# Four transformer layers: the residual restarted by TensorE, layer-norm roots split over GpSimd and ScalarE

**Trace summary.** One profiled execution on the slowest core, in us unless ns is written; L12 is line 12 of the kernel. 1 busy time (PEld: TensorE's weight loads), 2 busy tenths in 40 slices (PEclk: granted clock), 3 DMA queues, 4 the chain that ended last, 5 costly groups with the idle time before them and its releaser, 6 DMA issues.

```text
span 127.1 us, 2337 instructions; the slowest of 8 cores (126.5 to 127.1 us)
## 1 busy us (share of the span) xinstructions
PE 115.7 (91%) x755; PEld 82.4 (65%) x763; DVE 85.8 (67%) x353; ACT 72.2 (57%) x155; POOL 35.0 (28%) x63
## 2 busy tenths in 40 slices
PE   5999999789999999979998899989997999999992
PEld 1573848458655677847787587758676768656662
DVE  6665596879973486876777865776597584543560
ACT  5413599868999905455445262538045515977520
POOL 7946700490029208230400331040304040000000
DMA  3889998960012100000000000000000000012201
GB/s 64 178 185 307 294 334 175 267 253 6 0 52 87 34 0 0 3 0 5 0 0 0 0 0 5 0 0 0 3 0 5 0 0 0 0 29 75 69 0 41
DMA packets 3456, 7.85 MB, mean 62 GB/s; under 512 B 722, under 2 KB 2290, under 8 KB 2932
## 3 DMA queue, kind: packets, MB, share of 16 engines
q1 hardware_dynamic: 3298, 7.63, 21.3%
q10 hardware_dynamic: 146, 0.07, 0.2%
HBM read 6.52 MB, written 0.13 MB: 52 GB/s over the span
## 4 chain that ended last, share of the span: by engine, by line
PE 62%; DVE 18%; ACT 9%; issue 5%; POOL 3%; ACTq 0%; DVEq 0%
PE PS L1287 9%; PE PS L1275 9%; DVE mom L772 4%; PE PS L1472 4%; PE PS L1144 4%; PE PS L1098 4%; PE PS L1465 3%; POOL rt L479 3%; ACT Hd L604 3%; PE PS L1117 2%; DVE Xn L807 2%; PE PS L1405 2%; DVE Cen L787 2%; PE PS L1428 2%; DVE var L786 2%
## 5 line engine op out<-in xcount | busy, mean ns | idle before, releaser
L479 POOL TENSOR_TENSOR rt<-var,power 128x2 f32<-128x2 f32 x28 | 19.1, 696 | 58.4 <-DVE var L786 44.0
L604 ACT ACTIVATE Hd<-PS,moev 128x512 f32<-128x512 f32 x32 | 19.9, 694 | 5.0 <-PE PS L1275 3.2
L964 DVE SCALAR_TENSOR_TENSOR Tmp<-PS,moev,Wb 128x256 f32<-128x256 f32 x14 | 6.8, 482 | 11.6 <-PE PS L1287 8.2
L1287 PE MATMUL PS<-Hd,w2m 128*64 128x256 f32 x112 | 14.3, 388 | 0.3 <-ACT Hd L604 0.2
L1098 PE MATMUL PS<-warm 128*128 128x512 bf16 x35 | 11.5, 436 | 2.0 <-DVE warm L707 1.5
L772 DVE BATCH_NORM_STATS2 mom<-PS 128x6 f32<-128x128 f32 x24 | 7.1, 296 | 7.0 <-PE PS L1472 4.1
L1275 PE MATMUL PS<-SA,w1h 128*128 128x512 f32 x28 | 11.7, 417 | 0.0
L1287 PEld LDWEIGHTS PS<-Hd,w2m 128*64 128x64 f32 x112 | 7.3, 136 | 6.0 <-ACT Hd L604 3.3
L1275 PE MATMUL PS<-SA,w1l 128*128 128x512 f32 x28 | 11.1, 396 | 0.0
L1144 PE MATMUL PS<-ident,Xn 128*128 128x128 f32 x20 | 6.5, 325 | 3.0 <-DVE Xn L807 2.6
L532 ACT COPY XT<-PS 128x128 f32<-128x128 f32 x9 | 2.4, 265 | 11.6 <-PE PS L1144 11.6
(11 more groups left out here) (242 smaller groups left out, 263.2 us busy)
## 6 DMA issues: line engine op xcount, KB each, us to landing
w1r<-in_w1e SPq DMA_DIRECT2D x2, 1024.0 KB, 13.7
w2m<-in_w2e SPq DMA_DIRECT2D x2, 512.0 KB, 14.4
bd<-in_bd SPq DMA_DIRECT2D x1, 1024.0 KB, 12.1
f<-in_f SPq DMA_DIRECT2D x1, 1024.0 KB, 14.5
Wb<-CTx SPq DMA_DIRECT2D x16, 64.0 KB
wa<-in_wa SPq DMA_DIRECT2D x1, 386.5 KB, 4.0
f<-in_f SPq DMA_DIRECT2D x1, 256.0 KB, 13.7
rows<-in_rows SPq DMA_DIRECT2D x1, 256.0 KB, 16.1
```

The costliest lines, as they stand in the source:

```text
L479: gp.tensor_tensor(rt[:, slot, c], var[:, slot, c], power[:, c], ALU.pow).then_inc(done[j], 1)
L604: ac.activation(Hd[:, i % HBUFS, c, :], up_bank(e, c), ACT.Gelu if m == 0 else ACT.Relu, bias=b1a[:, m, e, c:c + 1]).then_inc(up_read, 1)
L964: ve.scalar_tensor_tensor(dst, down_slot(e), b2c[:, m, e:e + 1], Wb[:, e, :], ALU.add, ALU.mult).then_inc(down_read, 1)
L1287: ins = te.matmul(down_slot(e)[s * D:(s + 1) * D, :], w2m[m][:, e, c * D:(c + 1) * D], Hd[:, i % HBUFS, c, s * S:(s + 1) * S], start=(c == ...
```

**Timings so far.**

| | before |
|---|---|
| median of 3 runs | 128.86 us |
| the profiled execution's own time | 128.87 us |
| its span, slowest core | 127.1 us (cores: 126.5 to 127.1) |
| granted TensorE clock | 1.000 on every core |
| busy | PE 115.7, DVE 85.8, ACT 72.2, POOL 35.0 us |
| chain that ended last | PE 62%, DVE 18%, ACT 9%, issue 5%, POOL 3% |
| group L479, POOL, `rt` | 28 instructions, 696 ns each, 19.1 us |

**Task.**

```python
def _linear_attn(x, Wq, Wk, Wv, Wo, bo):
    q = softmax(split(x @ Wq) * scale, axis=-1)     # over the 8 numbers of a head
    k = softmax(split(x @ Wk) * scale, axis=-2)     # over the tokens
    v = split(x @ Wv)
    context = einsum('bhnd,bhne->bhde', k, v)
    out = einsum('bhnd,bhde->bhne', q, context)
    return merge(out) @ Wo + bo

for i in range(4):
    h = layernorm(x, ln1_g[i], ln1_b[i])
    x = x + _linear_attn(h, Wq[i], Wk[i], Wv[i], Wo[i], bo[i])
    h = layernorm(x, ln2_g[i], ln2_b[i])
    x = x + (gelu(h @ W1[i] + b1[i]) @ W2[i] + b2[i])
```

**Patch.**

- **Residual.** VectorE writes no `Xb` any more, except for the one that GpSimd makes before layer 0. TensorE restarts the sum in PSUM from the centred tile: `Cen` times the identity, then the bias row times the identity. The mean that `Cen` lacks is constant over a token's 64 numbers, so that the later layer norms don't see it; VectorE sums the means in `means`, and TensorE adds them in the last layer, together with `H`. x now lies in the same two PSUM banks through all the layers.
- **Query copies.** Turned query tile 0 is copied by VectorE and tile 1 by ScalarE (before: the other way round).
- **Keys' constant.** The product of the key weights with the norm's bias is constant over the tokens, and softmax over the tokens cancels it: its matmul of 256 columns is left out. The value's constant moves ahead of both turns, and the warm-up matmuls ahead of layer 0 are left out.
- **Roots.** In the second half of each layer both tiles' roots are taken together by ScalarE as exp(-0.5 ln(v)); the moments of both tiles come first. In the first half of layers 1 to 3 GpSimd takes tile 0 and ScalarE tile 1. ScalarE also takes the roots ahead of layer 0 and behind layer 3, with table sets loaded by hand.
- **Second half.** VectorE copies both turned tiles, and the rising matmuls come as tile 0 of chunk 0, both tiles of chunk 1, tile 1 of chunk 0.

The core of the diff (renamed semaphores and declarations left out):

```diff
+            if n < LN_L1:
+                return PS[:, j, 0:P]
+            second = (n - LN_L1) % 2
...
-            reciprocal_root(1, guarded2, 2, root2)
-            reciprocal_root(0, guarded, 4, root)
             pool.wait_ge(u_ready, 1)
             gp.tensor_tensor(cols(Xb[:, :]), cols(U[:, :]), row(rows1[:, 0, 0, :], NG), ALU.add).then_inc(xb_ready, 1)
-            for n in range(5, 5 + 2 * LAYERS):
-                reciprocal_root(0, guarded, n, root)
+            for l in range(1, LAYERS):
+                pool.wait_ge(guarded[0], 3 + l)
+                gp.tensor_tensor(rt[:, 0, 0:NS], var[:, 0, 0:NS], power[:, 0:NS], ALU.pow).then_inc(root[0], 1)
...
+            def root_of(n, js, again=False):
+                g = slice(NS * js[0], NS * (js[-1] + 1))
+                for j in js:
+                    act.wait_ge(moments[j], measured(n) + 1)
+                slot = 1 if again else 0
+                ac.activation(logv[:, slot, g], mom[:, g, 2], ACT.Ln, scale=(1 + EPS if again else 1) / D,
+                              bias=tiny[:, slot:slot + 1]).then_inc(log_ready, 1)
+                logs.append(n)
+                act.wait_ge(log_ready, len(logs))
+                ins = ac.activation(rt[:, slot, g], logv[:, slot, g], ACT.Exp, scale=-0.5)
+                ins.then_inc((root2 if again else root)[js[0]], 1)
...
-            def keep(n, src, ready):
-                for j in range(NJ):
+            def keep(n, src, ready, root_first=False, again=False):
+                for j in range(NJ):
+                    if root_first:
+                        root_of(n, [j], again)
...
+            ac.preload_act_table_set(LOG_AND_EXP)
+            keep(LN_L1, back_ps, h_kept, root_first=True, again=True)
             act.wait_ge(l1_in, L1_DMAS * 16)
+            RISES = 3
             for l in range(LAYERS):
+                if l:
+                    root_of(ln_first(l), [1])
                 turned_out(ln_first(l))
+                if l == 0:
+                    root_of(LN_L1, [0, 1])
                 act.wait_ge(kshift_ready, l + 1)
                 for j in range(NJ):
...
-                act.wait_ge(qt_made[0], l + 1)
-                ac.copy(tile(Qf, 0), qt_ps(0)).then_inc(qt_read[0], 1)
+                act.wait_ge(qt_made[1], l + 1)
+                ac.copy(tile(Qf, 1), qt_ps(1)).then_inc(qt_read[1], 1)
+                root_of(ln_second(l), [0, 1])
                 ac.preload_act_table(ACT.Gelu)
-                turned_out(ln_second(l))
                 act.wait_ge(ff_b1_ready, l + 1)
                 for j in range(NJ):
                     for c in range(HC):
-                        act.wait_ge(fup_made, (l * NJ + j) * HC + c + 1)
-                        ac.activation(Hd[:, j, c, 0:W].rearrange("p (s t) -> p s t", s=NS), fup_ps(j, c), ACT.Gelu,
+                        act.wait_ge(fup_made, RISES * l + ((1, 2), (3, 2))[j][c])
+                        ac.activation(Hd[:, j, c, 0:W].rearrange("p (s t) -> p s t", s=NS), fup_ps(c, [j]), ACT.Gelu,
                                       bias=lvecs[:, l, 4 + c:5 + c]).then_inc(fup_read, 1)
-                if l < LAYERS - 1:
-                    ac.preload_act_table(ACT.Exp)
-            keep(("moe", 1), fdown_ps, [h1_ready] * NJ)
+                ac.preload_act_table_set(LOG_AND_EXP)
+            keep(("moe", 1), x_ps, [h1_ready] * NJ, root_first=True)
             turned_h_out(1)
             operand_out(1)
+            ac.preload_act_table(ACT.Tanh)
             experts(1)
             act.wait_ge(back_made[0], 2)
...
+                if together:
+                    for j in range(NJ):
+                        spread_of(j)
+                for j in range(NJ):
+                    if not together:
+                        spread_of(j)
                     centre(j)
                     if between and j < NJ - 1:
...
+            def roots_at(n, j):
+                by_pool = measured(("moe", 0)) + 1
+                if n == LN_L1:
+                    return by_pool + 1
+                layer = LAYERS if isinstance(n, tuple) else (n - LN_L1) // 2
+                if j:
+                    return by_pool + layer
+                return by_pool + 2 * layer + 1 + (n == ln_second(layer))
+            def norm(n, j, dst, done, again=None, together=False):
                 dve.wait_ge(centred[j], measured(n) + 1)
+                if by_scalar(n, j):
+                    slot, both = 0 if again is None else 1, together or (n == LN_L1 and again is None)
+                    made = (root if again is None else root2)[0 if both else j]
+                    dve.wait_ge(made, again or roots_at(n, 0 if both else j))
+                    r = rt[:, slot, NS * j:NS * (j + 1)]
+                    ve.tensor_tensor(cols(tile(dst, j)), cols(tile(Cen, j)), wide(r, NS), ALU.mult).then_inc(done, 1)
+                    return
                 if again is None:
-                    dve.wait_ge(root[j], measured(n) + 1)
+                    dve.wait_ge(root[j], roots_at(n, j) if n in ALL_FIRST else measured(n) + 1)
...
                 if l:
                     n = ln_first(l)
-                    measure(n, [fdown_ps(j) for j in range(NJ)], EPS, fdown_made, l, between=residual(fdown_ps, l, 0))
+                    measure(n, [x_ps(j) for j in range(NJ)], EPS, fdown_made, l)
                     norm(n, 0, Xn, normed[0])
-                    residual(fdown_ps, l, 0)(1)
                     norm(n, 1, Xn, normed[1])
+                    step(ve.tensor_tensor(means[:, :], means[:, :], mom[:, :, 1], ALU.add))
...
-                dve.wait_ge(qt_made[1], l + 1)
-                ve.tensor_copy(tile(Qf, 1), qt_ps(1)).then_inc(qt_read[1], 1)
+                dve.wait_ge(qt_made[0], l + 1)
+                ve.tensor_copy(tile(Qf, 0), qt_ps(0)).then_inc(qt_read[0], 1)
                 n = ln_second(l)
-                measure(n, [att_ps(j) for j in range(NJ)], EPS, att_made, l + 1)
+                measure(n, [x_ps(j) for j in range(NJ)], EPS, att_made, l + 1, together=True)
                 dve.wait_ge(ff_b1_made, l + 1)
                 ve.tensor_tensor(lvecs[:, l, 4:4 + HC], ff_b1_ps, lvecs[:, l, 4:4 + HC],
                                  ALU.add).then_inc(ff_b1_ready, 1)
-                norm(n, 0, Xn, normed[0])
-                for j in range(NJ):
-                    residual(att_ps, l, 1)(j)
-                norm(n, 1, Xn, normed[1])
+                for j in range(NJ):
+                    norm(n, j, Xn, normed[j], together=True)
+                dve.wait_ge(xt_made[0], n + 1)
+                ve.tensor_copy(tile(XT, 0), turned(0, n)).then_inc(xt_read[0], 1)
                 turned_out(n)
+                if l == 0:
+                    step(ve.tensor_copy(means[:, :], mom[:, :, 1]))
+                elif l < LAYERS - 1:
+                    step(ve.tensor_tensor(means[:, :], means[:, :], mom[:, :, 1], ALU.add))
+                else:
+                    ve.tensor_tensor(means[:, :], means[:, :], mom[:, :, 1], ALU.add).then_inc(means_ready, 1)
+                step.settle()
                 for e in range(l * E // LAYERS, (l + 1) * E // LAYERS):
                     split_weights(e)
-            measure(("moe", 1), [fdown_ps(j) for j in range(NJ)], EPS, fdown_made, LAYERS)
+            measure(("moe", 1), [x_ps(j) for j in range(NJ)], EPS, fdown_made, LAYERS)
             operand(1)
             experts(1)
             dve.wait_ge(back_made[1], 2)
...
+            def restart(n, j):
+                pe.wait_ge(centred[j], measured(n) + 1)
+                te.matmul(x_ps(j), ident[:, :], tile(Cen, j), start=True, stop=False)
+            def bias_row(l, which, j):
+                te.matmul(x_ps(j), ident[:, :], row(rows1[:, l, which, :], NS), start=False, stop=False)
...
             for l in range(LAYERS):
                 n = ln_first(l)
-                if l == 0:
-                    keep_warm(WARM_LAYERS, PS[:, 3, :])
-                te.matmul(k_ps, bd1[:, l, 1, :], both(ln1_b[:, l, :]), start=True, stop=False)
                 te.matmul(q_ps, ln1_b[:, l, :], both(bd1[:, l, 0, :]), start=True, stop=False)
                 if l == 0:
                     for j in range(NJ):
                         pe.wait_ge(h_kept[j], 1)
-                turn_tile(n, 0)
                 te.matmul(v_ps, ln1_b[:, l, :], both(bd1[:, l, 2, :]), start=True, stop=False)
-                turn_tile(n, 1)
+                for j in range(NJ):
+                    turn_tile(n, j)
                 pe.wait_ge(bd1_g_ready, l + 1)
                 def keys(j):
-                    return te.matmul(k_ps[:, j * P:(j + 1) * P], bd1_g[:, l, 1, :], tile(XT, j), start=False,
-                                     stop=j > 0)
+                    return te.matmul(k_ps[:, j * P:(j + 1) * P], bd1_g[:, l, 1, :], tile(XT, j), start=True, stop=True)
                 def rows_of(dst, w, j):
                     return te.matmul(dst[:, j * P:(j + 1) * P], tile(XT, j), bd1_g[:, l, w, :], start=False, stop=j > 0)
...
```

(131 more changed lines are left out.)

10 lines of the change are left out of this document (3 added, 7 removed).

**Estimate beforehand.** No engine's total was taken to bound the layers, so each was priced by its path: 128.86 - 0.6 - 0.2 + 0.3 - 0.15 = about 128.2 us, set at 128.1 for the keys' constant, range 127.2 to 129.2.

**After the run.** The changed kernel takes 126.87 us, the median of four runs, where the kernel before took 128.86. One of the four runs, at 138.82 us, was in a slow state (granted clock 0.83 to 0.86 on one die) and is left out of the ratio; the other three took 126.59 to 126.92 us. The profiled span went from 127.1 to 124.9 us, at a granted TensorE clock of 0.998 to 1.000 on the cores.

The account below looks back on a forecast made before the run.

Parts of the forecast that it names:

- Second half forecast as even: Second half of layers 0 to 2: earlier roots against a later first turn and later second GELU, taken as no change.
- the first turn comes later, the second slightly earlier: Second half: both tiles' restart and bias row stand before the first turn; 0.71 us of such matmuls stood between the turns.
- the longer middle rise delays the second GELU: Second half: the longer middle rise makes the second GELU later; no size of its own, counted in an even half.
- Roots of the first halves: First halves, layers 1 to 3: keys' maximum 0.4 to 0.5 us earlier; net gain about 0.2 each, 0.6 in all.
- 0.2 to 0.3 given back in the middle: Middle of the first half: extra identity matmuls on TensorE ahead of the mixing matmul cost 0.2 to 0.3 us.
- The 0.1 us that I took off for the keys' constant: Left-out keys' constant matmul, unpriced in the sum: forecast set at 128.1 us, a little under about 128.2.
- the 0.21 that I took for any small activation: First half, tile 1's root on ScalarE: a small activation takes 0.21 us, so logarithm and exponential end near 62.55.
- Layer 0: First half of layer 0, whose roots were four powers in a row: a gain of about 0.2 us.
- Layer 3: Second half of layer 3: `H` matmuls move behind the centring, two for means precede the falling matmuls; loss of 0.3 us.
- Behind the layers: Norm behind layer 3: a gain of about 0.15 us, with the table loads just hidden.
- the table load: ScalarE's table loads behind layer 3 were taken as just hidden; one not hidden was part of the 129.4 us case.

**Why the prediction was wrong.**

The forecast was 128.1 us, 0.76 under before, with a range of 127.2 to 129.2; measured were 126.87. The direction was right and the size was not. In this part a half is measured from the start of its own moments to the start of the next ones.

**The cause of the measured gain.** 1.6 of the 2.0 us come from the order and the PSUM banks of the rising matmuls. Before, the last of them (tile 1, chunk 1) reused the banks of the first, so TensorE waited for the end of the first GELU, ran that rise, and only then began the falling matmuls, 0.95 us after the GELU began. In the new order both tiles' chunk 1 share two banks that no GELU has read yet, the wait is gone, and the falling matmuls begin 0.55 us after the GELU began. Two runs show it from both sides: with only this wait put back into the changed kernel it takes 128.47 us, 1.60 more; with only the rises regrouped in the kernel before, without any other part of the change, it takes 127.14 us, 1.64 less than the 128.78 of the kernel before on the same chip, with 0.41 to 0.43 us less in each of the four second halves. In the traces the eight halves became 2.19 us shorter, and the wait alone accounts for 1.61 to 1.69 of it.

**Second half forecast as even: the step that failed.** I said that the first turn comes later, the second slightly earlier, and "the longer middle rise delays the second GELU", and so put the change of this half at nothing. The gain from the dropped wait was no term of the sum at all: it measured 0.40 us in each of the four layers. The first turn came as said: 1.72 us from the moments before, 1.76 after. The second tile gained more than "slightly": the copy of its turned tile starts 2.28 us from the moments instead of 2.78, and because TensorE no longer has the late second turn ahead of the first rise, the first GELU starts at 3.01 us instead of 3.27. With the second halves' roots back on GpSimd that start is 3.31, so the joint roots on ScalarE carry it. The longer middle rise delayed the second GELU by only 0.06 us: it starts 0.43 us behind the first instead of 0.37. And the wait that the diff takes out was not followed, though the chain of the kernel before goes straight through it (first GELU, last rise, falling matmuls). Without it the 12 records of all rises take 1.22 us together and end about when the first GELU does. The halves of layers 1 and 2 went from 5.36 and 5.37 us to 4.70: 0.26 up to the first GELU, 0.40 between it and the falling matmuls.

**Roots of the first halves: right in size, with two terms missing that partly cancel.** Forecast 0.4 to 0.5 us earlier for the keys' maximum, with 0.2 to 0.3 given back in the middle, so about 0.2 a layer. The maximum comes 0.36 us earlier, the middle takes 0.18 longer, and the half is 0.18 us shorter. With the second root back on GpSimd the half was 8.48 us against 8.12 after and 8.30 before, which is the same split. But the 0.18 is not the price of the restart matmuls alone, as I had it. They delay the matrix that ScalarE makes behind the mixing matmul by 0.31 us, just over my 0.2 to 0.3, and the exchange of the query copies, which I had not priced, gives back 0.13; in layer 0, where nothing is restarted in the middle, the matmul with the queries comes 3.88 us behind the maximum instead of 4.01. The 0.1 us that I took off for the keys' constant did not show either: with the second root back on GpSimd the maximum comes 3.86 us behind the moments, and 3.85 before. ScalarE's logarithm took 0.29 us and not the 0.21 that I took for any small activation.

**Layer 0: mis-sized.** Forecast 0.2 us, measured 0.05 in the first half, and even that does not come from the roots: the maximum comes 4.06 us behind the moments instead of 3.99, and the middle takes 0.12 less. ScalarE makes a root and copies a tile of `H`, twice over, and TensorE waits for the second copy before the value's constant, which now stands ahead of both turns:

```profile
48.41 0.25 ACT L665 COPY H<-PS 128x128 f32<-128x128 f32 x1
...
48.80 0.67 PE L1461 MATMUL PS<-bd,ln_b 128*128 128x256 f32 x2 [0.77 <-ACT H L665]
...
49.31 0.38 PE L1205 MATMUL PS<-ident,Xn 128*128 128x128 f32 x2
```

**Layer 3: right in size by two errors.** Forecast a loss of 0.3 us, measured 0.23. But the `H` and mean matmuls cost 0.90 us, not 0.3: without them the half is 4.70 us long instead of 5.60. The rest of the change, which shortened this half by 0.66 and 0.67 us in layers 1 and 2, paid 0.67 of it.

**Behind the layers: nothing instead of 0.15 us.** The normed tile starts 1.45 us behind the moments instead of 1.50, but TensorE is still in its row of warm-up matmuls, and turns `H` 2.63 us after the moments in both kernels. Nor was the table load hidden here: it ends at 100.43 us, 0.50 behind the end of tile 0's moments (99.93), and the logarithm waits for it.

```profile
99.15 1.28 ACT L718 ACT_TABLE_LOAD   x1
...
100.44 0.30 ACT L548 ACTIVATE logv<-mom,tiny 128x2 f32<-128x2 f32 x1
...
102.26 0.38 PE L1308 MATMUL PS<-ident,H 128*128 128x128 f32 x2
```

**What stays of the rest.** All of the change but the dropped wait is worth 0.3 us of the time net (128.47 us with the wait put back, against 128.78 for the kernel before on the same chip) and 0.60 us in the halves of the traces; the other 0.3 us are lost outside the spans, and why is not shown. The roots would be worth far more. Taken back to GpSimd alone, those of the second halves lengthen the halves by 1.82 us (the time by 1.5) and those of the first halves by 1.10 (the time by 1.2). The residual on TensorE takes a large part of it: 0.31 us in each first half of layers 1 to 3, of which the query copies give back 0.13, and 0.90 at the end. It also takes a part of another 0.31 us in each second half of layers 1 and 2: with their roots on GpSimd these halves take 5.26 us, and 4.95 in the kernel before with only its rises regrouped. How that 0.31 divides between the restart matmuls, VectorE's second copy and the order of moments and rises was not tried; leaving out the second halves' bias rows, half of these matmuls, gave back 0.10.

**What to carry to other kernels.**

When a diff changes buffers or PSUM banks, list the waits that it drops and look each one up in the chain of the kernel before; such a dropped wait was worth 1.6 us here, and all the rest of the change 0.3 net. A matmul that adds a residual is free only while TensorE waits for something else: the same 0.22 us cost 0.05 in the second halves of layers 0 to 2, where the turn is nearly held by the normed value as well, and all of it in layer 3, where more matmuls stand ahead of the turn. Taking an engine's part away may also delay another tile through an in-order queue, so a part's value must be measured in the arrangement in which it stands: the second halves' roots were worth 0.56 us in layer 1 and 0.10 in layer 3.

**What the runs showed of the hardware.**

- A table load of ScalarE takes 1.28 us, and the next activation starts at once: loaded from 73.07 us, logarithm at 74.36. The Trainium skill, "ScalarE: Activation LUTs", section "What ACT_TABLE_LOAD costs", gives about 1.28 us and a drain of about 1.38 us on top; the load agrees, and the drain did not appear in this trace, neither behind the load nor ahead of it (the last GELU ends at 73.05).
- The load that ends at 74.35 us is over as tile 1's moments end (73.99 + 0.30 = 74.29), so it costs the path next to nothing there. It is only just hidden: the chain of the kernel after runs through the four GELUs, this load and the logarithm, and behind layer 3, where tile 0's logarithm stands behind the load, it holds that logarithm by 0.50 us.
- A power of 128 x 2 numbers takes GpSimd 0.69 to 0.72 us, and logarithm and exponential on ScalarE, the second starting after the first, take 0.53 us (61.54 to 62.07).
- A matmul of `Cen` or the bias row with the identity adds 0.22 us to TensorE's queue (the chain of the kernel after shows 0.22 for most of them), however little it adds to the result.
